# Half slots taken in pairs on every engine, and a third of the kv products moved to GpSimd

**Profile.** How to read it: one execution, slowest core, us unless ns; L and a number is a source line. 1 busy time by engine, 2 the same in 40 slices (tenths; PEclk the granted TensorE clock), 3 DMA queues, 4 the chain that set the end, 5 groups by cost and what they waited for, 6 DMA issues and landing times.

```text
span 2651.5 us, 53724 instructions; the slowest of 8 cores (2623.2 to 2651.5 us)
## 1 busy us (share of the span) xinstructions
PE 2347.3 (89%) x17760; PEld 1006.4 (38%) x17760; DVE 1636.6 (62%) x2919; ACT 1337.1 (50%) x3235; POOL 340.0 (13%) x279
## 2 busy tenths in 40 slices
PE   4897799899999999997769978999999999999967
PEld 2443333333344333333325433344333333434323
DVE  5343677477767867883434227776786788677622
ACT  2235566366556655662113246655665566566510
POOL 0001121110011011011320001011001101101105
PEclk9997899899999999998879989999999999999988
DMA  8897986654445344326695464444434443344167
GB/s 213 196 254 156 227 198 155 149 144 118 118 146 150 108 138 126 116 69 186 194 320 193 150 173 112 123 122 157 130 101 140 132 117 105 117 152 134 57 175 270
DMA packets 174124, 407.05 MB, mean 154 GB/s; under 512 B 50976, under 2 KB 81952, under 8 KB 172192
## 3 DMA queue, kind: packets, MB, share of 16 engines
q1 hardware_dynamic: 141744, 330.19, 41.5%
q0 software_dynamic: 14384, 37.76, 8.2%
q10 hardware_dynamic: 17728, 35.66, 4.3%
HBM read 323.85 MB, written 109.05 MB: 163 GB/s over the span
## 4 chain that ended last, share of the span: by engine, by line
PE 53%; DVE 18%; issue 11%; DMA 9%; ACT 6%; ACTq 1%; POOLq 1%; DVEq 1%; SPq 0%; POOL 0%
PE ps_xy L1651 12%; PE ps_xy L1672 12%; DVE nm L1174 7%; DVE pool L1269 5%; PE ps_s L1395 5%; PE ps_s L1410 3%; PE ps_xy L1395 2%; PE ps_pm L1537 2%; PE ps_s L1507 2%; PE ps_pm L1587 2%; ACT pool L882 2%; PE ps_s L1494 2%; DMA pool<-scr_wd 2%; PE ps_s L1361 1%; PE ps_xy L1410 1%
## 5 line engine op out<-in xcount | busy, mean ns | idle before, releaser
L1651 PE MATMUL ps_xy<-pool 128*128 128x512 bf16 x3072 | 795.5, 383 | 33.2 <-DVE pool L1284 21.9
L893 ACT ACTIVATE pool<-ps_s,nm 128x1024 bf16<-128x1024 f32 (+4 forms) x480 | 478.5, 997 | 415.1 <-DVE nm L1174 410.3
L1174 DVE TENSOR_REDUCE nm<-ps_s 128x1 f32<-128x1024 f32 (+4 forms) x480 | 510.6, 1064 | 155.1 <-PE ps_s L1512 137.7
L1672 PE MATMUL ps_xy<-pool 128*128 128x512 bf16 x1536 | 379.5, 387 | 52.4 <-DMA pool<-scr_wd 25.9
L1269 DVE TENSOR_TENSOR pool<-pool 128x1024 bf16<-128x1024 bf16 (+8 forms) x768 | 366.4, 520 | 25.8 <-PE ps_pm L1590 21.5
L1651 PEld LDWEIGHTS ps_xy<-pool 128*128 128x128 bf16 x3072 | 247.3, 98 | 349.3 <-issue 146.8
L424 POOL TENSOR_TENSOR pool<-pool,rt 128x768 bf16<-128x768 bf16 x128 | 191.0, 1508 | 1289.2 <-DVE rt L1225 1288.9
L882 ACT ACTIVATE pool<-ps_s,nm 128x192 bf16<-128x192 f32 x512 | 208.2, 419 | 200.2 <-DVE nm L1164 197.2
L1284 DVE SCALAR_TENSOR_TENSOR pool<-pool,ps_xy 128x512 f32<-128x512 f32 x192 | 132.1, 688 | 170.5 <-ACT pool L960 162.4
L1507 PE MATMUL ps_s<-pool 64*128 64x512 bf16 (+3 forms) x928 | 190.2, 373 | 40.8 <-ACT pool L882 33.7
L1672 PEld LDWEIGHTS ps_xy<-pool 128*128 128x128 bf16 x1536 | 135.0, 99 | 230.5 <-issue 101.2
(11 more groups left out here) (125 smaller groups left out, 2710.0 us busy)
## 6 DMA issues: line engine op xcount, KB each, us to landing
pool<-scr_gu SPq DMA_DIRECT2D x168, 512.0 KB, 3.7
pool<-scr_wd SPq DMA_DIRECT2D x56, 768.0 KB, 7.4
pool<-x SPq DMA_DIRECT2D x44, 512.0 KB, 9.2
pool<-qD SPq DMA_DIRECT2D x64, 256.0 KB, 6.1
pool<-kD SPq DMA_DIRECT2D x64, 256.0 KB, 6.8
pool<-qtD SPq DMA_DIRECT2D x64, 256.0 KB, 8.1
out<-pool ACTq DMA_DIRECT2D x32, 512.0 KB, 8.5
pool<-wguT POOLq DMA_DIRECT2D x24, 512.0 KB, 9.9
```

The lines of the kernel that those rows point to most:

```text
L893: a.activation(out=self.E[:, e0:e0 + w], in_=self.ring[sl][:, 0:w], func=AF.Exp, bias=self.nm[hp][:, j:j + 1], accum_out=self.acc[hp][:, j ...
L1174: ch.did(v.tensor_reduce(out=self.nm[n % 2][:, j:j + 1], in_=self.ring[sl][:, 0:w], axis=AXX, op=ALU.max, negate=True), s["mx"], NPC * n + ...
L1651: mm = t.matmul(ps, self.wgu[U % NWG][:, 1024 * part + 128 * dc:1024 * part + 128 * dc + 128], self.xb[:, 512 * dc:512 * dc + 512], start= ...
L1672: mm = t.matmul(ps, self.h[:, 512 * hc + 128 * tc:512 * hc + 128 * tc + 128], self.wd[:, 512 * hc:512 * hc + 512], start=hc == 0, stop=hc ...
```

**Starting point.**

- median of 3 runs: 2651.6 us (2651.02 to 2653.37)
- the profiled execution: 2653.07 us, slowest core's span 2651.5 us
- spans of the cores: 2623.2 to 2651.5 us
- granted TensorE clock: 0.960 to 0.966
- TensorE busy: 2347.3 us (89%)
- VectorE busy: 1636.6 us (62%)
- ScalarE busy: 1337.1 us (50%)
- GpSimd busy: 340.0 us (13%)

**Computes.**

```python
def layer(x):                                  # (16, 2048, 1024) float32
    xn = layernorm(x)
    q, k, v = heads(xn @ Wq.T), heads(xn @ Wk.T), heads(xn @ Wv.T)      # 16 heads of 64
    scores = causal(q @ k.T / 8)
    out_t = softmax(within block and block before) @ v                  # blocks of 64 rows
    att = softmax(scores)
    pcs[r, s] = sum over rows l of block r of att[l, s] * exp(index_decays[l])
    w = decayed running sum of pcs over blocks before r, normalised     # (32, 2048) a head
    kv[r] = einsum("s,sd,se->de", w[r], k, v)                           # 32 matrices of 64x64
    out_lin = q[block r] @ kv[r]
    s = merge(tw * out_t + (1 - tw) * out_lin) @ Wc.T
    h = silu(xn @ w_gate.T / 127) * (xn @ w_up.T / 127)                 # 3072 wide, int8 values
    return x + s * silu(h @ w_down.T / 127)
```

**Modification.** Every engine goes through the half slots two at a time. TensorE does the units of both, then the steps of the first, the FFN halves of both, and the steps of the second. VectorE does the softmax work of both, the FFN work of both, the products of both. ScalarE does factor, steps and unit of each, with the FFN's tanh after the unit of the first, where it was ahead of everything. Some neighbours in `UNITS` change places. Products whose block number leaves 2 on division by 3 (7 of the 24: blocks 2, 5, 8, 11, 14 of the first group, 2 and 5 of the second; 4800 of 16448 elements a partition) are made by GpSimd, with a semaphore of their own (`vp`).

```diff
--- before.py
+++ after.py
@@ -29,10 +29,10 @@
 
 UNITS = [(0, 0, "W", 0, 0), (1, 1, "H", 15, 0), (2, 2, "H", 1, 0), (3, 0, "H", 15, 1), (4, 1, "H", 14, 0),
          (5, 2, "T", 2, 0), (6, 0, "H", 14, 1), (7, 1, "W", 1, 0), (8, 2, "H", 2, 0), (9, 0, "H", 13, 0),
-         (10, 1, "H", 13, 1), (11, 2, "T", 3, 0), (12, 0, "H", 12, 0), (13, 2, "H", 12, 1), (14, 1, "H", 3, 0),
+         (10, 2, "T", 3, 0), (11, 1, "H", 13, 1), (12, 0, "H", 12, 0), (13, 2, "H", 12, 1), (14, 1, "H", 3, 0),
          (15, 0, "W", 2, 0), (16, 1, "H", 11, 0), (17, 2, "H", 11, 1), (18, 0, "H", 10, 0), (19, 1, "H", 5, 0),
-         (20, 2, "H", 4, 0), (21, 0, "W", 3, 0), (22, 1, "H", 9, 0), (23, 2, "H", 10, 1), (24, 0, "H", 6, 0),
-         (25, 2, "T", 0, 0), (26, 1, "H", 8, 0), (27, 2, "H", 9, 1), (28, 0, "H", 7, 0), (29, 2, "T", 1, 0)]
+         (20, 2, "H", 4, 0), (21, 0, "W", 3, 0), (22, 2, "H", 10, 1), (23, 1, "H", 9, 0), (24, 2, "T", 0, 0),
+         (25, 0, "H", 6, 0), (26, 2, "H", 9, 1), (27, 1, "H", 8, 0), (28, 0, "H", 7, 0), (29, 2, "T", 1, 0)]
 UNIT_AT = {u[0]: u for u in UNITS}
 PIECES = [u for u in UNITS if u[2] != "T"]
 NPC = len(PIECES)
@@ -78,6 +78,8 @@
 
 
 VW = vw_table()
+VP = [k for k in range(len(VW)) if VW[k][1] % 3 == 2]
+VD = [k for k in range(len(VW)) if VW[k][1] % 3 < 2]
 NVW = len(VW)
 NVB = 8
 NWG = 4
@@ -122,7 +124,7 @@
                  "st", "mv", "rs", "lnx", "lntr", "lncp", "xns",
                  "qk", "qe", "ke", "kt", "kte", "ve", "sq0", "sq1", "skt0", "skt1", "sv0", "sv1", "sv2",
                  "S", "mx", "ex", "df", "fx", "C", "rt", "ews", "ewt", "ewe", "pcs", "pce", "w", "we",
-                 "vw", "kv", "kve", "y", "ye", "yo0", "yo1",
+                 "vw", "vp", "kv", "kve", "y", "ye", "yo0", "yo1",
                  "ld0", "ld1", "lt0", "lt1", "lk0", "lk1",
                  "gu", "th", "a", "dn", "wf", "t2", "g", "go0", "go1", "lw0", "lw1", "lw2", "lw3", "wd0", "wd1", "wd2", "wd3", "xb",
                  "fy0", "fy1", "s", "sx", "xo"]
@@ -408,6 +410,8 @@
                     g.wait_ge(s["pcs"], 4 * H * (b + 1))
                     g.dma_start(out=self.wc_sb.rearrange("p (c m) -> p c m", c=8),
                                 in_=self.wcT).then_inc(s["wc"], 16)
+                if i > 0:
+                    self.pool_vw(g, n - 1, hs)
                 self.pool_ffn(g, b, i, hs)
 
     def ewt_at(self, n, q):
@@ -846,28 +850,33 @@
         a.wait_ge(s["su_p"], 3 + b)
         for i in range(17):
             n = b * H + i
-            for hs in range(32):
-                self.act_ffn(a, b, i, hs)
-                if i < 16 and hs in (16, 30):
-                    self.act_factor(a, n, hs // 30)
-                if i > 0:
-                    self.act_second(a, n - 1, hs)
-                    for jp in range(2):
-                        if hs == HS_YE[jp] + 1:
-                            self.act_ystore(a, b, n - 1, jp)
-                if hs not in UNIT_AT:
-                    continue
-                h, sl, kind, c, part = UNIT_AT[hs]
-                if kind == "T":
-                    if c < 2 and i < 16:
-                        self.act_ewt(a, n, c)
-                    if c >= 2 and i > 0:
-                        self.act_ewt(a, n - 1, c)
-                elif i < 16:
-                    if kind == "W":
-                        self.act_window(a, n, c, sl)
-                    else:
-                        self.act_piece(a, n, c, part, sl)
+            for h2 in range(0, 32, 2):
+                for hs in (h2, h2 + 1):
+                    if i < 16 and hs in (16, 30):
+                        self.act_factor(a, n, hs // 30)
+                    if i > 0:
+                        self.act_second(a, n - 1, hs)
+                        for jp in range(2):
+                            if hs == HS_YE[jp] + 1:
+                                self.act_ystore(a, b, n - 1, jp)
+                    self.act_unit(a, i, n, hs)
+                    if hs == h2:
+                        self.act_ffn(a, b, i, hs)
+
+    def act_unit(self, a, i, n, hs):
+        if hs not in UNIT_AT:
+            return
+        h, sl, kind, c, part = UNIT_AT[hs]
+        if kind == "T":
+            if c < 2 and i < 16:
+                self.act_ewt(a, n, c)
+            if c >= 2 and i > 0:
+                self.act_ewt(a, n - 1, c)
+        elif i < 16:
+            if kind == "W":
+                self.act_window(a, n, c, sl)
+            else:
+                self.act_piece(a, n, c, part, sl)
 
     def act_window(self, a, n, q, sl):
         s = self.sem
@@ -921,7 +930,8 @@
         if hs == HS_WE:
             a.wait_ge(s["w"], m + 1)
             if m > 0:
-                a.wait_ge(s["vw"], NVW * m)
+                a.wait_ge(s["vw"], len(VD) * m)
+                a.wait_ge(s["vp"], len(VP) * m)
             a.activation(out=self.w2.rearrange("p (k t) -> p k t", t=2), in_=self.dup(self.ps_m),
                          func=AF.Copy).then_inc(s["we"], 1)
         for jp, end in ((1, 16), (0, 24)):
@@ -1119,42 +1129,50 @@
         for i in range(17):
             n = b * H + i
             m = n - 1
-            for hs in range(32):
-                self.dve_ffn(v, ch, b, i, hs)
-                if i < 16:
-                    if hs in (15, 29):
-                        self.dve_nmin(v, ch, n, hs // 29)
-                    if hs in (18, 31):
-                        self.dve_facc(v, ch, n, hs // 31)
-                    if hs == 19:
-                        self.dve_rr(v, ch, n, 0)
-                    if hs == 20:
-                        self.dve_fr(v, ch, n, 0)
+            for h2 in range(0, 32, 2):
+                for hs in (h2, h2 + 1):
+                    self.dve_softmax(v, ch, i, n, hs)
+                for hs in (h2, h2 + 1):
+                    self.dve_ffn(v, ch, b, i, hs)
                 if i > 0:
-                    if hs == 0:
-                        self.dve_rr(v, ch, m, 1)
-                    if hs == 1:
-                        self.dve_C(v, ch, m, 1)
-                if i < 16 and hs in UNIT_AT:
-                    h, sl, kind, c, part = UNIT_AT[hs]
-                    if kind == "W":
-                        self.dve_window(v, ch, n, c, sl)
-                    if kind == "H":
-                        self.dve_piece(v, ch, n, c, part, sl)
-                if i < 16:
-                    if hs in (15, 29):
-                        self.dve_diff(v, ch, n, hs // 29)
-                    if hs in (18, 31):
-                        self.dve_Z(v, ch, n, hs // 31)
-                    if hs == 19:
-                        self.dve_rt(v, ch, n, 0)
-                    if hs == 20:
-                        self.dve_C(v, ch, n, 0)
-                if i > 0:
-                    if hs == 0:
-                        self.dve_fr(v, ch, m, 1)
-                        self.dve_rt(v, ch, m, 1)
-                    self.dve_vw(v, ch, m, hs)
+                    for hs in (h2, h2 + 1):
+                        self.dve_vw(v, ch, m, hs)
+
+    def dve_softmax(self, v, ch, i, n, hs):
+
+        m = n - 1
+        if i < 16:
+            if hs in (15, 29):
+                self.dve_nmin(v, ch, n, hs // 29)
+            if hs in (18, 31):
+                self.dve_facc(v, ch, n, hs // 31)
+            if hs == 19:
+                self.dve_rr(v, ch, n, 0)
+            if hs == 20:
+                self.dve_fr(v, ch, n, 0)
+        if i > 0:
+            if hs == 0:
+                self.dve_rr(v, ch, m, 1)
+            if hs == 1:
+                self.dve_C(v, ch, m, 1)
+        if i < 16 and hs in UNIT_AT:
+            h, sl, kind, c, part = UNIT_AT[hs]
+            if kind == "W":
+                self.dve_window(v, ch, n, c, sl)
+            if kind == "H":
+                self.dve_piece(v, ch, n, c, part, sl)
+        if i < 16:
+            if hs in (15, 29):
+                self.dve_diff(v, ch, n, hs // 29)
+            if hs in (18, 31):
+                self.dve_Z(v, ch, n, hs // 31)
+            if hs == 19:
+                self.dve_rt(v, ch, n, 0)
+            if hs == 20:
+                self.dve_C(v, ch, n, 0)
+        if i > 0 and hs == 0:
+            self.dve_fr(v, ch, m, 1)
+            self.dve_rt(v, ch, m, 1)
 
     def dve_window(self, v, ch, n, q, sl):
         s = self.sem
@@ -1251,26 +1269,36 @@
 
     def dve_vw(self, v, ch, m, hs):
         s = self.sem
+        for k in VD:
+            if VW[k][3] == hs:
+                ch.did(self.product(v, m, k), s["vw"], len(VD) * m + VD.index(k) + 1)
+
+    def pool_vw(self, g, m, hs):
+        s = self.sem
+        for k in VP:
+            if VW[k][3] == hs:
+                self.product(g, m, k).then_inc(s["vp"], 1)
+
+    def product(self, e, m, k):
+
+        s = self.sem
         p = (m % H) // 2
         vo = 64 * (m % 2)
-        for k, (jp, M, lo, at, on_pe) in enumerate(VW):
-            if at != hs:
-                continue
-            n = NVW * m + k
-            if k == 0:
-                v.wait_ge(s["we"], m + 1)
```

(86 more changed lines are left out.)

**Forecast.** The prediction took TensorE to bound the two long stages, busy 187 to 190 of every 200 us. From 2652 us it took 65 us for joined FFN halves and 20 us of idle: about 2567 us, range 2515 to 2640.

**After the run.** New time over old: 1.0233, so slower.

The changed kernel takes 2717.4 us (median of 5) against 2651.6 us: the ratio is 1.0233, 95% interval 1.021 to 1.0255. It is slower, by about 62 us. In two of the five executions the cores of one die had a lower clock (2871 and 2949 us): medians in this document are over all executions of a run, ratios over the undisturbed ones alone. The profiled execution took 2708.6 us; the slowest core spans 2707.0 us.

What follows compares the result with a forecast made beforehand.

Steps and rivals of the forecast that it cites:

- GpSimd has room, and its products come in time: GpSimd's seven products: 9.4 us a head beside 6.0 of some 60 us, started well ahead of their matmuls.
- The strongest case against: Score slots or GpSimd products slowed by VectorE stop TensorE 0.1 us more per pair than joining returns: near 2700 us; slower 0.16.
- VectorE loses 107 us of busy time, worth 20 us: Seven of 24 products leave VectorE, 29% of elements; freed reductions and products shorten TensorE's idle waits by 20 us.
- the 100 us that it named: TensorE's idle time in the two long stages, 10 to 13 us in 200; 20 us of it was to go.
- joining two FFN halves gives back 65 us: TensorE's FFN matmuls: 0.11 to 0.22 us a pair over 512 pairs, 56 to 113 us, taken as 65 us.
- the low end that was named: Joining two FFN halves on TensorE gives back at least 0.11 us a pair, of 0.11 to 0.22 us.
- the second unit of a pair finds its slot free: Score slot reused about 3.5 us later; a reduction of 1.06 us and an exponential of 1.00 us fit.

**Why the prediction was wrong.**

The prediction was 2567 us, faster; the kernel takes 2717 us, slower by 2.3%. **The main cause is that VectorE's instructions with two inputs in SBUF stand still while GpSimd runs its products.** With GpSimd's seven products a head left out, and all else as changed, the kernel took 2637 us, 0.66% under the kernel before; with them it is 2.33% over. That is some 79 us, more than the whole loss. With two memsets in place of each product, together of about its length, the same waits and the same handover, it took 2643 us, 0.57% under.

**That GpSimd has room, and its products come in time: right, and beside the point.** The estimate was 9.4 us a head; 299.1 us over 32 heads is 9.35 us. TensorE waited 0.3 us in all for a product of GpSimd. **The step that failed** is what GpSimd's products cost the others: the prediction priced them on GpSimd alone and put their cost to VectorE at nothing, without a reason. VectorE's 544 products took 381.6 us with GpSimd's products and 296.5 us without: 85 us of standing. Of its 224 products of 1024 elements the 54 that met a product of GpSimd took 2.10 us in the mean, the others 0.68 us. A product of 24 elements took 371 ns in the mean in place of 180. The strongest case against named a time near 2700 us, from the pairing's score slots or from GpSimd slowed by VectorE. Its number came close by luck: the pairing cost a third of the loss, and of the two engines it was VectorE that was slowed. With GpSimd's products in the old order, one half slot at a time, one VectorE product of 0.68 us took 4.48 us, through three of GpSimd's. Maxima, which read one operand from PSUM, stayed at 1064 ns throughout, and VectorE's FFN step with one input in SBUF and one in PSUM at 688 ns.

The Trainium skill has this, in "SBUF — State Buffer", section "Who interferes with whom": "A DVE instruction with two SBUF inputs contends with a GpSimd instruction that reads SBUF", but not with one that only writes. These runs agree with both halves: 1024 ns in the mean in place of 683 for 1024 elements in the kernel with GpSimd's products, 685 ns in the one with memsets. Its rule that on trn2 `tensor_reduce` never contends agrees as far as this kernel tries it: the maxima read PSUM, but a reduction of 24 elements from SBUF (`nmin`) took 177 ns before and 180 ns after, where the product of 24 elements went from 178 to 371.

**The trace before had the sign.** By form, VectorE before, a product of 192 elements took longer in the mean than one of 448. Six of the 64 met GpSimd's window scaling, which starts when `rt` is written, and took 1.95 us; the others took 0.25 us:

```profile
L1269 DVE TENSOR_TENSOR pool<-pool 128x192 bf16<-128x192 bf16 x64 | 26.1, 407 | 0.0
L1269 DVE TENSOR_TENSOR pool<-pool 128x448 bf16<-128x448 bf16 x64 | 24.5, 383 | 0.0
```

With the half slots in pairs and all products on VectorE the 192 elements took 251 ns, and it was the product of 576 that took 1056 ns in place of 452. The delay moves with the order.

**That VectorE loses 107 us of busy time, worth 20 us: the relief was undersized, and it never came.** With the seven products made by nobody, in the old order of one half slot at a time, VectorE's products took 271.1 us in place of 366.4, 95 us less, and the kernel took 2598.0 us, 57 us less. So each microsecond off VectorE was worth 0.6 us; the prediction held nearly none of it to be on TensorE's path, since TensorE was busy 187 to 190 of 200 us. Over the whole of the two stages (340 to 1295 us and 1520 to 2470 us) TensorE's idle time was 155 us and not the 100 us that it named. In pairs the same relief was worth 1.4%, some 37 us. In the changed kernel VectorE's busy time rose, from 1636.6 us to 1671.1 us.

**That joining two FFN halves gives back 65 us: the size was near, the conclusion wrong.** In one place eight matmuls from start to next start took 1.83 us after (1054.48 to 1056.31), against 2 x 0.97 before: 0.11 us a pair, the low end that was named, or 56 us over 512 pairs. With the pairing alone TensorE's busy time was 43 us lower. But its idle time rose from 304 to 377 us, so none of it was left.

**That the second unit of a pair finds its slot free, since a maximum of 1.06 us and an exponential of 1.00 us fit into the 3.5 us until it is needed: wrong.** It left out what stands ahead of the maximum on VectorE. With all products on VectorE the pairing was 0.74% slower than before, some 20 us: TensorE's waits for exponentials rose from 58 to 132 us. In a typical place a piece made at 830.34 had its maximum at 835.85, behind an FFN step that stood for ScalarE's tanh and four products that took 2.92 us. With only TensorE in pairs the time was that of before (1.0003), with waits for exponentials of 173 us: by these waits the drained slots ate what the joining gave, though the two weren't tried apart, and the rest of the pairing's loss lies in the order of VectorE and ScalarE. A part of it is standing behind GpSimd's window scaling (VectorE's products 391.9 us in place of 364.3). How the loss splits between the two engines wasn't tried.

**The clock was left out.** The granted clock is 0.943 to 0.949 after, 0.960 to 0.966 before. After a stand of 3.11 us it was at 0.50 (1.2 GHz) for most of 6 us, and 11 matmuls took 4.07 us where 12 take 2.76. But the clock doesn't follow the time alone: in pairs with the seven products left out it was 0.943 to 0.955, and that kernel is faster than the one before. What the clock costs here in all isn't shown. With GpSimd's products in the old order TensorE's busy time was 2394.4 us for the work that took 2347.3 before.

In ratios it adds up: pairing +0.74%, relief in pairs -1.40% (1.0074 to 0.9934), GpSimd's products +2.99% (0.9934 to 1.0233), in all +2.33%. This holds for this order of steps only: GpSimd's products cost 5.0% in the old order (0.9785 to 1.0287, the latter known to 1%), and 3.0% in pairs. VectorE's products stood 175 us behind them in the one (446.5 - 271.1) and 85 us in the other (381.6 - 296.5).

**What to carry to other kernels.**

Before work moves from VectorE to GpSimd, ask what VectorE runs in those microseconds: work with two inputs in SBUF stands until GpSimd, if it reads SBUF too, is through, and a short instruction can lose many times its length (2.22 us for one of 0.18 us here). A group by form in which a small shape takes longer than a larger one is a sign that it happens already. To price such a move, run it once with the work made by nobody and once with memsets in its place; the first gives the most that can be had (here 57 us), the second tells blocking from lateness.

An in-order engine that takes its work in larger lots makes the first piece of the next lot wait for the whole of the last one. Count what stands ahead on that engine, not only the lengths of the two steps that free a buffer.

**What the runs showed of the hardware that was not expected.**

- A waiting VectorE instruction isn't always let in between two of GpSimd's: one product of 0.68 us took 4.48 us through three GpSimd products in a row (4.76 us), the second and third of which began after it. The longest of that kernel (products on GpSimd, old order) took 6.3 us.
- GpSimd is slowed far less: in the changed kernel its products of 1024 elements took 1921 ns in the mean, 1901 ns the 8 of 64 that met no VectorE instruction with two inputs in SBUF, 2413 ns the longest. All its products took 299.1 us there and 319.6 us in the old order, 7% more, where VectorE's stood 175 us.
- VectorE's bf16 product of 1024 elements, which reads two inputs and writes SBUF, took 685 ns in the kernel with GpSimd's memsets against 683 ns before: a GpSimd instruction that only writes doesn't hold it.
- Taking 95 us of work from an engine that is busy 62% of the span, beside one that is busy 89%, made the kernel 57 us faster.
